# A redesigned front, scan order and tail in the last attention layer of a four-part block

### Which function is being tuned?

```python
# L0: linear attention with decay over x (2, 1024, 128), added to x, then 4 layers of a 16-expert top-1 FFN
# L1 (S = 1024, D = 128, H = 16 heads of HD = 8, B = 2), then a residual top-1 FFN of 8 experts
x = layernorm(x + ...)
ctrl = x @ W_ctrl + b_ctrl       # update gate, angles, candidate, q, k, v, alpha, beta, output gate
q, k, v = (heads(silu(causal_conv4(t))) for t in (q_in, k_in, v_in))
q, k = q * rsqrt(sum(q*q) + 1e-12), k * rsqrt(sum(k*k) + 1e-12)
u, r, c = sigmoid(ug), 1 - sigmoid(ug), silu(cand)
def step(vec, St):               # a scan over the S positions
    x1, x2 = pairs(vec) @ W_block
    vec = u * (x1*cos - x2*sin, x1*sin + x2*cos) + r * c
    St = alpha * St + beta * outer(k, v - St.T @ k)
    return vec, St, St.T @ q
out = (concat(rmsnorm(reads), rmsnorm(vecs)) @ W_out + b_out) * sigmoid(og)
```

### Which lines change?

- Expert layers: the scatters of the first two groups of tiles wait for the expert results 10 tiles ahead.
- Layer norm: the residual addition goes to GpSimd, the centring to ScalarE and to one operation of two scalars on VectorE.
- Convolutions: the control projection stays in PSUM and is read there by three taps on VectorE; ScalarE writes the fourth tap, with the bias, at evacuation. They run by sequence, in six parts.
- Two of the four sine and cosine planes leave VectorE: ScalarE scales and GpSimd adds. Keys are scaled at each copy of four steps, queries by GpSimd. Update and candidate planes, three quarters of v and of q, and the output gate move into the scan's first steps.
- Alpha and beta: 32 products of 32 columns in place of 64 of 16.
- Scan: three state buffers; filling products in steps 0 to 6; other places for the expert work.
- Recursion and tail: an eighth-level vector join, mean-square products widened to 128 columns, other places for them, identity products replaced by a GpSimd multiply and add, transposed states shared between ScalarE and VectorE, another order at the end.

```diff
+    PACE = (10, 10)
...
-    SQUARES_AT, LEN_AT, TURN_AT = {25: 0, 27: 1}, {27: 0, 29: 1}, {30: 0}
-    VMS_AT = {19 + n: range(3 * n, min(3 * n + 3, NT)) for n in range(6)}
-    VINV_AT = 26
-    IDLE_AT = {c: 2 if c < 25 else 1 for c in range(5, NC - 3) if c not in (26, 28)}
-    PV_AT = {NC - 6 + 2 * n: n for n in range(3)}
+    PIECES_AT = 8
+    SQUARES_AT, LEN_AT, TURN_AT, NORMED_AT = {23: 0, 24: 1}, {25: 0, 26: 1}, {26: 0, 28: 1}, {28: 0, 30: 1}
+    VMS_AT = {19 + n: range(4 * n, 4 * n + 4) for n in range(4)}
+    VINV_AT = 24
+    IDLE_AT = {c: 2 for c in range(5, 19)}
+    PV_AT = {25: 0, 27: 1, 28: 2, 29: 3}
...
+    FILL_AT = {0: 3, 1: 2, 2: 2, 3: 2, 4: 3, 5: 3, 6: 2}
...
-        X = [v.rearrange("p (c h i) -> p c h i", h=HP, i=HD) for v in (xcur_f, u[0][:, 0:XN])]
+        X = [v.rearrange("p (c h i) -> p c h i", h=HP, i=HD) for v in (xcur_f, u[0][:, 0:XN], u[0][:, XN:2 * XN])]
+        NX = len(X)
...
+                        if g < len(PACE):
+                            pool.wait_ge(y_ev, l * NS + min(NS, t + PACE[g]))
...
+            for g in range(NG):
+                tt = slice(g * G, (g + 1) * G)
+                pool.wait_ge(ld_rows[g], 32)
+                pool.wait_ge(attn_added, UNITS_READ[g])
+                pool.tensor_tensor(xres[:, tt, :], xres[:, tt, :], xcur[:, tt, :], ALU.add).then_inc(rows_added, 1)
...
+            def plane_summed(i):
+
+                pool.wait_ge(sincos, 4)
+                pool.wait_ge(cos_ready, 4 + i)
+                step(pool.tensor_tensor(mpl[:, 0, i, :], mpl[:, 0, i, :], cos_part[2 * i], ALU.add))
...
+            binv = abraw[:, :, 0:HP]
+            step(pool.tensor_tensor(binv, ab[:, :, HP:2 * HP], nstd[:, 0, :].rearrange("p (t h) -> p t h", t=C), ALU.mult))
+            for tt in (slice(0, KB), slice(KB, C)):
+                pool.tensor_tensor(bKc[:, tt, :, :], Kc[:, tt, :, :],
+                                   binv[:, tt, :].unsqueeze(3).to_broadcast([P, tt.stop - tt.start, HP, HD]),
+                                   ALU.mult).then_inc(bk_ready, 1)
...
+            pool.wait_ge(unit_ready, 2)
+            q_all = Qc.rearrange("p t h i -> p (t h) i")
+            step(pool.tensor_tensor(q_all, q_all, nstd[:, 1, :].unsqueeze(2).to_broadcast([P, C * HP, HD]), ALU.mult))
...
+            def plane_scaled(r, i):
+
+                pool.wait_ge(u_ready, HALF * (r + 1))
                 step(pool.tensor_tensor(mpl[:, r, i, :], mpl[:, r, i, :], (u0p, u1p)[r], ALU.mult))
-            pool.wait_ge(pa_ev, C_EV)
-            pool.wait_ge(unit_ready, 2)
+
+            def plane_kept(r):
+
+                pool.wait_ge(pa_ev, JOB_EV[f"u{r}1"])
+                pool.tensor_tensor(zpl[:, r, :], zpl[:, r, :], (r0p, r1p)[r], ALU.mult).then_inc(planes_ready, 1)
...
+                if t < VEC_AT:
+                    if t == 2:
+                        plane_summed(1)
+                    elif t == 4:
+                        plane_scaled(0, 0)
+                        plane_scaled(0, 1)
+                    elif t == 5:
+                        plane_kept(0)
+                    elif t == 6:
+                        plane_scaled(1, 0)
+                        plane_scaled(1, 1)
+                    elif t == 7:
+                        plane_kept(1)
...
+            def add_v(n):
+
+                tt = slice(ORDER[n] * G, (ORDER[n] + 1) * G)
+                pool.wait_ge(gv_ready, n + 1)
+                step(pool.tensor_tensor(gv[:, tt, :], gv[:, tt, :], gate[:, tt, :], ALU.mult))
+                pool.tensor_tensor(xres[:, tt, :], xres[:, tt, :], gv[:, tt, :], ALU.add).then_inc(xg_ready, 1)
...
+            def conv(k):
+
+                n, b = k // B, k % B
+                o = post[n].rearrange("p (b t) -> p b t", b=B)[:, b, :]
+                dve.wait_ge(conv_in_ready, HALF * (k + 1))
+                step(dve.tensor_tensor(o[:, 0:K - 1], o[:, 0:K - 1], edge[:, n, 0:K - 1], ALU.subtract))
+                for j in range(K - 2, -1, -1):
+                    a = K - 1 - j
+                    c = dve.scalar_tensor_tensor(out=o[:, a:S], in0=conv_in[k % 2][:, 0:S - a], scalar=taps[:, n, j:j + 1],
+                                                 in1=o[:, a:S], op0=ALU.mult, op1=ALU.add)
+                    if j:
                         step(c)
                 c.then_inc(conv_done, 1)
...
+            def unit(n):
+
+                dve.wait_ge(len_ready, 2 * n + 2)
+                dve.reciprocal(nstd[:, n, :], nstd[:, n, :]).then_inc(unit_ready, 1)
                 dve.wait_ge(unit_ready, n + 1)
 
-            conv(0)
-
-            dve.wait_ge(pa_ev, 2 * NG + 2)
-            step(dve.tensor_scalar(kp, angp, 1.0 / TWO_PI, ROUND, ALU.mult, ALU.add))
-            step(dve.tensor_scalar(kp, kp, ROUND, None, ALU.subtract))
-            step(dve.scalar_tensor_tensor(out=angp, in0=kp, scalar=-TWO_PI_HI, in1=angp, op0=ALU.mult, op1=ALU.add))
...
+                if t >= NX:
+                    dve.wait_ge(r_ready, t - NX + 1)
...
+            def conv_input(n, g):
+                b, h = g // HALF, g % HALF
+                act.wait_ge(conv_mm, n * NG + g + 1)
+                act.activation(post[n][:, g * 512:(g + 1) * 512], PS[:, 2 + 2 * b + h, :], ACT.Identity,
+                               bias=edge[:, n, K - 1:K], scale=taps[:, n, K - 1:K]).then_inc(conv_in_ready, 1)
...
+            chunked(1, Qc, 0)
+            value(0)
...
+                if t == 1:
+                    for n in (0, 2):
+                        w = slice(n, n + 1)
+                        act.wait_ge(cos_ready, 3 + n // 2)
+                        act.activation(cos_part[n], cosp, ACT.Identity, bias=wblk[:, w], scale=n2wblk[:, w]).then_inc(cos_ready, 1)
                 if t:
                     act.wait_ge(x_new, 2 * t)
                     decayed(t)
-                if t % G == 2 and t > G:
+                if t % G == 3 and t > G:
                     reads_evac(t // G - 1)
-                if 2 <= t < 2 + NG:
-                    g = t - 2
+                if t == 1:
...
-            def ctrl(part, g):
-                pe.matmul(abank(), wc[:, OFF[part]:OFF[part + 1]], xT[:, g * 512:(g + 1) * 512],
-                          start=True, stop=True).then_inc(pa_mm, 1)
+            def conv_input(n, g):
+                b, h = g // HALF, g % HALF
+                if n:
+                    pe.wait_ge(conv_done, (n - 1) * B + b + 1)
+                part = OFF[(4, 3, 5)[n]]
+                pe.matmul(PS[:, 2 + 2 * b + h, :], wc[:, part:part + D], xT[:, g * 512:(g + 1) * 512],
+                          start=True, stop=True).then_inc(conv_mm, 1)
 
...
+            def alpha_beta(steps):
+
+                for t in steps:
+                    k = t % (C // 2)
+                    m = pe.matmul(PS[part_rows(t // (C // 2)), 6, k * 2 * H:(k + 1) * 2 * H], by_step(xT[:, :], t),
+                                  wc[:, OFF[6]:OFF[8]], start=True, stop=True)
...
+                for n in range(FILL_AT.get(t, 0) if part.start == 0 else 0):
+                    pe.matmul(o, ident[:, :], ident[:, :], start=True, stop=True)
...
-                m = pe.matmul(PS[:, 6, tt:tt + 1], vsq[:, b, t * P:(t + 1) * P], vmean[:, :], start=True, stop=True)
+                m = pe.matmul(PS[:, 6, tt:tt + P], vsq[:, b, t * P:(t + 1) * P], vmean[:, :].to_broadcast([P, P]), start=True, stop=True)
...
-            def add_v(n):
-                pe.wait_ge(gv_ready, n + 1)
-                if n < 2:
-                    pe.wait_ge(m_ready, n + 1)
-                bank = ORDER[n] if n < 2 else 2 + n
-                for t in range(G):
-                    pe.matmul(PS[:, bank, t * D:(t + 1) * D], ident[:, :], gv[:, ORDER[n] * G + t, :], start=(t == 0), stop=False)
...
-            for c in range(NC - 2, NC):
-                for b in range(B):
-                    pe.wait_ge(s_ready[b], c)
-                    correct(b, c)
-
-            turn(1)
-            project_v(3)
+            for b in range(B):
+                pe.wait_ge(s_ready[b], NC - 1)
+                correct(b, NC - 1)
+
+            project(0)
             mean_squares(2)
             mean_squares(3)
-            add_v(0)
-            project(0)
+            project(1)
             turn(2)
-            add_v(1)
-            project(1)
             turn(3)
-            add_v(2)
             project(2)
-            add_v(3)
             project(3)
 
 

```

More of the change, by code:

```diff
@@ L109, in build @@
[L109 to L114, removed]
-    VPER = 4
-    U_EV = 5 * NG + 3 * 2
-    V_EV = U_EV + NG
-    C_EV = V_EV + 2 * 2
+    ROUTE_AT = 2
+    GATE_AT = 5
+    FILL_AT = {0: 3, 1: 2, 2: 2, 3: 2, 4: 3, 5: 3, 6: 2}
@@ new lines, in build @@
+    HALVES_AT, halves, at = {}, 0, 8
+    for n in range(NT):
+        if n in (4, 5, 7, 8, 10, 11, 13, 14, 15):
+            HALVES_AT[at] = (2 * n, 2 * n + 1)
+            at += 1
+        else:
+            HALVES_AT[at], HALVES_AT[at + 1] = (2 * n,), (2 * n + 1,)
+            at += 2
+        halves += 2
```

(93 more changed lines are left out.)

536 lines of the change are left out of this document (298 added, 238 removed).

### What does the profiler show before the change?

One profiled execution on the slowest core, in us unless ns is written; L12 is line 12 of the kernel. 1 busy time (PEld: TensorE's weight loads), 2 busy tenths in 40 slices (PEclk: granted clock), 3 DMA queues, 4 the chain that ended last, 5 costly groups with the idle time before them and its releaser, 6 DMA issues. The chain is left out here.

```text
span 725.0 us, 15359 instructions
## 1 busy us (share of the span) xinstructions
PE 626.1 (86%) x5147; PEld 545.8 (75%) x5147; DVE 479.9 (66%) x1259; ACT 439.3 (61%) x1098; POOL 378.3 (52%) x430
## 2 busy tenths in 40 slices
PE   2969999889997999789993897949977968779997
PEld 2669999579993999679982386728866757668896
DVE  7624356824575356742117799997699999998525
ACT  3463567546674567456673677665687677766322
POOL 6460044701454044724460138695789999989140
PEclk9889999999999999999997788756999999999868
DMA  9983352163223622122212000000000000000002
GB/s 173 268 297 64 81 127 62 49 130 74 71 53 86 116 67 57 50 63 64 67 45 59 1 2 1 1 1 0 2 1 1 1 0 2 1 0 3 2 1 59
DMA packets 61694, 39.91 MB, mean 55 GB/s; under 512 B 9042, under 2 KB 57202, under 8 KB 61618
## 3 DMA queue, kind: packets, MB, share of 16 engines
q1 hardware_dynamic: 57138, 29.63, 18.4%
q0 software_dynamic: 4480, 9.30, 3.7%
HBM read 20.31 MB, written 18.59 MB: 54 GB/s over the span
## 5 line engine op out<-in xcount | busy, mean ns | idle before, releaser
L684 POOL DMA_INDIRECT sorted_x<-xrow,pos x93 | 90.8, 977 | 161.9 <-DVE pos L1066 136.3
L2011 PE MATMUL PS<-W2s,hbuf 128*128 x992 | 139.4, 284 | 0.0
L1996 PE MATMUL PS<-xTs,swt 128*128 128x128 f32 x992 | 134.3, 280 | 1.9 <-ACT xTs L1529 1.7
L2011 PEld LDWEIGHTS PS<-W2s,hbuf 128*128 128x128 f32 x992 | 127.3, 192 | 0.1
L1996 PEld LDWEIGHTS PS<-xTs,swt 128*128 128x128 f32 x992 | 123.6, 196 | 2.6 <-DVE swt L1118 2.0
L1534 ACT ACTIVATE hbuf<-PS 128x512 f32<-128x512 f32 x124 | 73.8, 595 | 45.2 <-PE PS L1996 45.2
L1118 DVE COPY swt<-W1s 128x512 f32 x84 | 36.5, 438 | 95.4 <-PE PS L1996 92.6
L2209 PEld LDWEIGHTS PS<-ident,W1s 128*128 128x128 f32 x512 | 66.3, 207 | 15.7 <-issue 12.9
L2209 PE MATMUL PS<-ident,W1s 128*128 128x128 f32 x512 | 69.3, 292 | 7.6 <-POOL W1s L771 7.6
L1541 ACT ACTIVATE xrow<-PS,hbuf 128x144 f32<-128x144 f32 (+1 forms) x124 | 46.9, 378 | 42.9 <-PE PS L2011 41.8
L1691 ACT ACTIVATE W1s<-xrow,ab 128x128 f32<-128x128 f32 x128 | 39.2, 391 | 25.3 <-DVE xrow L1353 25.3
(11 more groups left out here) (385 smaller groups left out, 1397.8 us busy)
## 6 DMA issues: line engine op xcount, KB each, us to landing
hbuf<-sorted_x SPq DMA_DIRECT2D x124, 65.0 KB, 2.0
sorted_x<-slotbuf SPq DMA_DIRECT2D x45, 130.0 KB, 3.7
W2s<-in_L_ffn_W_dram SPq DMA_DIRECT2D x16, 256.0 KB, 6.7
W1s<-in_L_ffn_W_dram SPq DMA_DIRECT2D x1, 4096.0 KB, 17.1
sorted_x<-slotbuf SPq DMA_DIRECT2D x1, 2015.0 KB, 16.5
sorted_x<-xrow,pos POOLq DMA_INDIRECT x109, 2.4
xres<-in_L_attn_x_dram SPq DMA_DIRECT2D x4, 256.0 KB, 3.5
xrow<-results SPq DMA_DIRECT2D x4, 256.0 KB, 3.9
```

Source lines behind the costliest of these rows:

```text
L684: pool.indirect_dma_start(xs_dram[l + 1][:, :], bass.IndirectOffsetOnAxis(ap=pos[:, t:t + 1], axis=0), xrow[:, t % NR, 0:XW], None).then_i ...
L1996: m = pe.matmul(PS[:, 2 + n, f * P:(f + 1) * P], w1st[:, (c - 1) % WB, f * P:(f + 1) * P], xTs[:, n, :], start=True, stop=True)
L2011: m = pe.matmul(PS[:, 4 + n, 0:w], hTs[:, n, f * P:(f + 1) * P], W2s[:, f * YW:f * YW + (E - 1) * NF + w][:, bass.ds(w2, w)], start=(f == ...
```

### How long did it take before?

| what | us |
|---|---|
| median of the runs | 725.7 |
| profiled execution, its own time | 726.77 |
| its span | 725.0 |
| VectorE busy / ScalarE busy / GpSimd busy / TensorE busy | 479.9 / 439.3 / 378.3 / 626.1 |
| VectorE, GpSimd busy between 540 and 600 | 59.13, 57.13 |
| VectorE, TensorE busy between 680 and 700 | 4.45, 20.00 |

### What was expected?

Three stretches, each with its own limit: VectorE in the front, VectorE plus pauses in the scan, TensorE at a low clock in the recursion. Terms 20 + 4 + 11 = 35 us saved, so 691 us, range 676 to 712.

### Did it help?

The edit saved 5.4% of the run time.

| what | before, us | after, us |
|---|---|---|
| median of the runs compared | 725.91 (10 runs, 723.58 to 729.22) | 686.76 (9 runs, 684.92 to 690.23) |
| profiled execution, its own time | 726.77 | 687.23 |
| its span | 725.0 | 685.5 |
| VectorE / ScalarE / GpSimd / TensorE busy | 479.9 / 439.3 / 378.3 / 626.1 | 458.4 / 443.9 / 384.8 / 605.1 |

The ratio after to before is 0.9463, with an interval of 0.9441 to 0.9486: 39 us less.

A forecast was written before the change was run, and what follows sets the result against it.

The forecast's parts named there:

- The front's term: Front of the last layer: 61.5 us of unbroken VectorE work falls to about 42; 16 us credited.
- near second limit: Front: ScalarE, with an estimated 40 us of work in the same stretch, comes close to limiting it too.
- the count of 42: Front: about 42 us of VectorE's 61.5 us, first convolution operation to first key copy, remain after the change.
- Layer norm: 4 us credited: Layer norm ahead of the front's convolutions: 4 us saved, on top of the front's 16.
- Scan: 4 us credited: Scan, 469.87 to 650.26: third state buffer and earlier plane work remove part of two pauses; 4 us saved.
- an 8.57 us gap: Scan, at 515: a pause beyond VectorE's own work, while GpSimd multiplies planes; 8.57 us.
- the 6.26 us that I had read as a step: Scan, 583.57 to 589.83: a step paced by GpSimd, 6.26 us, making the scan longer than VectorE's work.
- Recursion and tail: 11 us credited: Chunk recursion and tail: 5 us from wider and fewer products, about 6 from identity products removed and earlier turning.
- 5 us on the wider products: Recursion, 680 to 700, clock 0.58: wider products and fewer others should keep more of the clock; 5 us.
- 6 on the removed identity products and earlier turning: End of the kernel: taking the identity products out and turning earlier shortens it by about 6 us.
- Paced scatters: zero credited: Expert layers: the paced scatters were put at zero gain.
- The rival: First scan steps stalled by early ScalarE and GpSimd work, expert layers held by scatters: 732 us; slower given 0.07.

### Why was the prediction right in direction and range, and where its terms were off?

The change took 39 us off, from 725.9 to 686.8, and 691 was forecast, with 35 us in three terms: 20 for the front with the layer norm, 4 for the scan, 11 for the recursion and tail. That the sum came within 4.2 us is in part luck: the front and the layer norm gave about 10 us more than credited, the scan gave nothing, and the expert layers began 2.3 us later in the trace after.

**Main cause: the front of the last layer, 22.9 us.** From VectorE's first convolution operation to the scan's first state update the traces have 62.95 us before and 40.03 after. VectorE was busy for 61.91 of them and is busy for 36.41. The 25.5 us less are of two kinds. At least 12 were no work at all: with GpSimd left nearly idle in the front of the kernel before, the same 36 VectorE operations took 49.55 us, a scaling of 1024 columns 0.75 us where it had taken up to 2.90, and three taps over 2048 columns 7.1 us where they had taken 9.45 and 9.79. That is 12.4 us. Two operations stayed long even there, beside what GpSimd still did (2.38 us against 0.75 for the first tap of 1024 columns, 4.34 against 2.29 for the scaling of the keys), and some 1.0 us of stretch is left in the kernel after, so my estimate from these lengths is 15 us of stretch gone and 10 to 11 of work that the change took from VectorE or moved into the scan. With two sine and cosine planes put back on VectorE the same stretch grew by 4.9 us and the kernel's median by 4.5, to 691.25. The waits that came in return are small: 1.27 us for ScalarE and 1.39 for GpSimd.

That the stretch went fits two things that the change does: the taps now read PSUM (each of them took about 1.28 us) and GpSimd's busy time in the front fell from 35.5 to 13.5 us. How much belongs to which was not run apart. PSUM makes the taps no quicker in themselves: two parts of 1023 columns took 7.84 us, and 2048 columns with both inputs in SBUF took 7.1 beside an idle GpSimd. The stretch went both ways: a GpSimd sum over 1024 columns took 4.50 us beside taps from SBUF and 2.38 beside taps from PSUM. The Trainium skill, "SBUF — State Buffer", section "Who interferes with whom", says that VectorE and GpSimd share a pair of SBUF ports, that an operation of VectorE with two SBUF inputs contends with a GpSimd instruction that reads SBUF, and that one with at most one SBUF input, outside the 2-port modes, does not. The traces agree for the taps: with two SBUF inputs they were stretched (9.45 and 9.79 us for what took 7.1 alone), and with one input in PSUM they were not (3.92 us for each of the six parts, of which one ran beside that GpSimd sum). The scalings of 1024 columns were stretched with one SBUF input; whether they ran in a 2-port mode, no run shows.

**The front's term was mis-sized: 16 us credited, 22.9 measured.** The sum was 61.5 us up to the first key copy, of which about 42 were counted as left to VectorE, less some 3.5 us because ScalarE, with an estimated 40 us of work, was to become a near second limit. Up to that copy the stretch is now 37.2 us, 24.3 less, so the credit was 8.3 us too low. The step that failed is the count of 42: VectorE is busy for 35.0 us of the 37.2, which is 7 of the 8.3 us. The count names no stretch beside GpSimd. The discount for a second limit was nearly right in size: 2.2 us of pauses, 1.27 of them for ScalarE. Behind the copy VectorE waits another 1.39 us, for GpSimd, which makes the 24.3 us 22.9 up to the first update.

ScalarE as a near second limit was real in the kernel before: there, with GpSimd quiet and VectorE's operations 12.4 us shorter, the stretch fell by 3.1 us only, since VectorE then waited 8.11 us for roots that stood on ScalarE behind a silu, two table loads and the evacuation of four update planes, and 1.15 us for ScalarE once more. The change moved those planes, and other evacuations, into the scan's first steps; ScalarE is busy for 34.6 of 40.0 us in the kernel after, against 47.1 of 63.0. Without such a move, taking most of the stretch away was worth only those 3.1 us.

**Not all parts of it were worth anything.** With keys and queries scaled in full on VectorE again, the kernel after took 685.46 us, no more than the 686.76 of the change. Each of the two full scalings took 2.29 us, and the seven key copies that become plain again are 2.5 us shorter together.

**Layer norm: 4 us credited, about 7 measured.** The convolutions start 4.85 us earlier, but that isn't the layer norm's gain, since the expert layers ahead of it begin anywhere between 73.1 and 75.6 us in traces of either kernel. From the end of the last expert product to the first convolution operation, the four traces of kernels with the old layer norm have 31.1 to 31.8 us and the four with the new one 24.6 to 25.0. Which of its edits did it was not run apart.

**Scan: 4 us credited, nothing measured** (176.42 us between the first and the last state update before, 176.46 after). I had read an 8.57 us gap as a wait for GpSimd, and a chain that ran over GpSimd products later on as a step paced by it. Both readings fell. With a third state buffer alone, by which the update waits for an older product of GpSimd's, the kernel before was as fast as without it (ratio 0.9997, 0.9969 to 1.0026), and the two long pauses of VectorE stayed, 8.6 us in place of 9.0. They end with ScalarE's multiplication by alpha, which stood behind evacuations that waited for TensorE. The steps that the chain attributed to GpSimd were no longer than their neighbours: seven of them took 37.03 us, with VectorE busy for 36.72, and the 6.26 us that I had read as a step were the distance of two GpSimd products, while the steps there took 5.07 to 5.53 us. The change did shorten VectorE's idle time in the scan, from 11.0 to 6.3 us, and gave it back as VectorE work, most of it moved in from the front: 2.5 us in key copies that now multiply, 1.75 for a reciprocal.

**Recursion and tail: 11 us credited, 11.8 measured, with the parts the wrong way round.** I had put 5 us on the wider products, with fewer others in that stretch, and 6 on the removed identity products and earlier turning. The width alone is worth about 9 in the traces: narrowed again in the kernel after it cost 9.3 us behind the last state update (696.9 against 686.8 in the medians), widened in the kernel before it saved 9.1 there (717.53 against 725.16, 7.6 in the medians). The mechanism was as forecast: with narrow products the granted clock stood at 0.50 while TensorE was busy 5.00 of 5.00 us, and 44 products ran in the time of 74. What was off is the size of both terms: the lower level lasted for 16.5 us (683.6 to 700.1) and some 3 us more at 711, and I had taken back only a part of it. For everything else in this stretch about 3 us remain, where 6 were credited. The stretch varies by 1 to 2 us between traces of like kernels (64.1, 65.5 and 66.2 with wide products in the new order), so these parts are no sharper than that. That the sum of 11 came so near the 11.8 is luck.

**Paced scatters: zero credited, zero measured** (303.0 us in the expert layers in both traces).

The rival, stalls in the first scan steps that give everything back, did not come: from the first update to the tenth the scan took 59.3 us, against 60.1 before.

### What carries over to other kernels?

An engine that is busy without a pause may still be losing time, so a count of what a change leaves on it, taken from lengths as they stand, can come out too high: compare the lengths of one form of operation along the stretch, and where the longest is two or three times the shortest, look at what the neighbour engine does just then. Before you discount a gain by a second limit, walk that engine's queue in order and ask whether the change moves what stands ahead of the awaited operation. And when a chain of waits runs over an engine, check the idle time of the one that is said to wait for it: without any, that engine only kept pace.

### What did the runs show that was not expected?

**TensorE's clock fell without a pause.** In the kernel before, products of 128 rows and 1 or 16 columns are mixed into a stretch in which TensorE shows 20.00 of 20.00 us busy (680 to 700), and the granted clock goes from 1.00 to 0.50, the level of 1.2 GHz; with the same products 128 columns wide it stays at 1.00, the level of 2.4 GHz. In the kernel after with narrow products it had fallen where TensorE paused, and then stayed at 0.50 through 15.00 of 15.00 busy us (655 to 670), while with wide ones it was back at 1.00 from 655 on. The Trainium skill, "TensorE: Matmul & The Clock Gate", section "Part 1: The HAM clock gate", has the gate set by how busy TensorE has been recently; these windows show that a TensorE that the profile calls busy throughout can still lose the clock.

**Wide products are nearly free.** Six of 128 columns took 0.94 us and six of one column 0.83, so columns that nobody reads cost 0.02 us for each product and bought 7.6 us in one kernel and 10.1 in the other.

**Contention comes in sizes.** A scaling of 1024 columns took 0.75 us alone, and 1.02, 1.18, 2.86 and 2.90 where a GpSimd operation ran beside it for part of its time or all of it; with GpSimd nearly idle, VectorE's operations in the front took 12.4 us less than their 61.9.
